# Low-digit one-hots of the counted tiles, first stage: from VectorE to ScalarE

### What does this kernel compute?

```python
def layer0(x):                       # two SAGE convolutions, mean over incoming edges
    deg_inv = where(deg > 0, 1 / max(deg, 1), 0)
    h = relu(x @ W_self1 + (segment_sum(x[src], dst) * deg_inv) @ W_neigh1 + b1)
    return h @ W_self2 + (segment_sum(h[src], dst) * deg_inv) @ W_neigh2 + b2
def layer1(x):                       # a message for each edge
    ef = (relu(edge_attr @ We1 + be1) @ We2 + be2) * sigmoid(edge_weight @ Wt + bt)
    msg = relu(concat([x[src], ef]) @ Wn1 + bn1) @ Wn2 + bn2
    return segment_sum(msg, dst) + x
x = layernorm(x + layer0(x))
out = layernorm(x + layer1(x))
```

### What does the change do?

In the first stage only, ScalarE makes `low_hot`. For each tile it writes the distance |low - column| with one activation; then one activation over the five tiles, in place, writes relu(1 - distance). The ring, its size and TensorE's waits stay. ScalarE does this in the slot of the tiles, behind its copy to `hot16` and ahead of its copies of products, its clears and its part of the nodes' work. VectorE leaves its comparison out, and before it makes new keys it waits until ScalarE has read the keys of two chunks before.

```diff
+    distance_ready = sem("distance_ready")
...
+            def low_hots(u):
+                ring, at, own = u // BODY % 2, u % BODY, slice(u % lows, u % lows + TILES)
+                act.wait_ge(keys_ready, u // BODY * KEY_LINKS + 4)
+                wait_for(act, built, plan.unit_of[u - lows + TILES - 1] + 1 if u >= lows else 0)
+                for j in range(TILES):
+                    last = nc.scalar.activation(low_hot[:, (u + j) % lows, :], t.iota[:], ACT.Abs,
+                                                bias=low[:, ring, at + j:at + j + 1], scale=-1.0)
+                last.then_inc(distance_ready, 1)
+                act.wait_ge(distance_ready, u // TILES + 1)
+                nc.scalar.activation(low_hot[:, own, :], low_hot[:, own, :], ACT.Relu,
+                                     bias=t.ones_col[:, 0:1], scale=-1.0).then_inc(low_hot_ready, 1)
...
                     nc.scalar.copy(hot16[:, s % WINDOW_HOTS], hot[:, s % WINDOW_HOTS]).then_inc(hot_halved, 1)
+                for u in tiles_of(units_at[s]) if first else []:
+                    if u % TILES == 0:
+                        low_hots(u)
                 for b in copied_at[s]:
...
             def keys_of(chunk):
                 own, ring = counted[:, chunk % 3], chunk % 2
+                if first:
+                    wait_for(dve, low_hot_ready, (chunk - 1) * (BODY // TILES))
                 dve.wait_ge(counted_in[chunk % 3], 16 * (chunk // 3 + 1))
...
-                if u % TILES == 0:
+                if u % TILES == 0 and not first:
                     wait_for(dve, built, plan.unit_of[u - lows + TILES - 1] + 1 if u >= lows else 0)
                     nc.vector.tensor_tensor(
                         low_hot[:, u % lows:u % lows + TILES, :], t.iota[:].unsqueeze(1).to_broadcast([P, TILES, P]),
                         low[:, ring, at:at + TILES].unsqueeze(2).to_broadcast([P, TILES, P]), ALU.is_equal).then_inc(low_hot_ready, 1)
```

### Where does the old version spend its time?

One profiled execution on the slowest core, in us unless ns is written; L12 is line 12 of the kernel. 1 busy time (PEld: TensorE's weight loads), 2 busy tenths in 40 slices (PEclk: granted clock), 3 DMA queues, 4 the chain that ended last, 5 costly groups with the idle time before them and its releaser, 6 DMA issues.

```text
span 7913.5 us, 107196 instructions
## 1 busy us (share of the span) xinstructions
PE 5990.1 (76%) x32520; PEld 3929.6 (50%) x32520; DVE 5353.4 (68%) x11308; ACT 2436.9 (31%) x2998; POOL 5783.7 (73%) x5857
## 2 busy tenths in 40 slices
PE   5778888888767888887677777777777777777776
PEld 4555555555545555555444444444444444444444
DVE  8999988888645555554476666666666666666666
ACT  2111222222110000000244444444444444444544
POOL 7777776666647777776577777777777777777776
PEclk8889999999878988998788888888888888888888
DMA  4467777888768988999544444444444444444443
GB/s 124 145 206 230 250 255 264 283 277 283 260 210 295 305 304 303 312 311 305 176 126 131 128 133 129 133 130 130 129 136 130 134 133 132 134 135 133 135 134 100
DMA packets 651269, 1523.95 MB, mean 193 GB/s; under 512 B 162961, under 2 KB 346917, under 8 KB 643014
## 3 DMA queue, kind: packets, MB, share of 16 engines
q1 hardware_dynamic: 463491, 1133.19, 42.7%
q0 software_dynamic: 187200, 383.76, 17.0%
HBM read 1374.92 MB, written 141.47 MB: 192 GB/s over the span
## 4 chain that ended last, share of the span: by engine, by line
POOL 38%; issue 12%; DMA 0%; PE 0%; DVE 0%; ACT 0%; POOLq 0%; SPq 0%; DVEq 0%; ACTq 0%
POOL messages_rows L1708 38%; DMA messages_rows<-y_d,src_idx 0%; DVE messages_p_msg L1901 0%; PE messages_p_msg L1786 0%; PE messages_win L1747 0%; PE messages_p_hid L1780 0%; POOLq L1705 0%; ACT messages_gate L1822 0%; DMA messages_sums<-in_message_base 0%; PE messages_win L1548 0%; ACT messages_product L1831 0%; DVE messages_parts L1895 0%; PE messages_win L1765 0%; DVE messages_piece_stats L1563 0%; DVE messages_hot L1916 0%
## 5 line engine op out<-in xcount | busy, mean ns | idle before, releaser
L1708 POOL DMA_INDIRECT messages_rows<-y_d,src_idx x3125 | 3043.0, 974 | 1001.4 <-issue 948.5
L1112 POOL DMA_INDIRECT sum_x_rows<-in_x,sum_x_edges x1525 | 1577.2, 1034 | 621.0 <-issue 432.9
L1112 POOL DMA_INDIRECT sum_z_rows<-z_d,sum_z_edges x1200 | 1162.1, 968 | 477.4 <-issue 347.9
L1786 PE MATMUL messages_p_msg<-Wm_e,messages_gated 128*128 128x128 f32 x6250 | 1013.8, 329 | 498.9 <-DVE messages_below L1911 498.4
L1786 PEld LDWEIGHTS messages_p_msg<-Wm_e,messages_gated 128*128 128x128 f32 x6250 | 936.8, 237 | 878.1 <-issue 876.8
L1901 DVE TENSOR_TENSOR messages_p_msg<-messages_p_msg,messages_rows 128x1024 f32<-128x1024 f32 x391 | 481.4, 1231 | 1214.5 <-DMA messages_rows<-y_d,src_idx 1023.9
L1216 PE MATMUL sum_x_build<-sum_x_key_hot,sum_x_low_hot 128*128 128x490 bf16 (+2 forms) x2900 | 826.9, 371 | 304.6 <-DVE sum_x_counts L1412 290.9
L1818 ACT ACTIVATE messages_parts<-messages_p_msg 128x1024 bf16<-128x1024 f32 x391 | 400.1, 1023 | 1815.0 <-DVE messages_p_msg L1901 1815.0
L1236 PE MATMUL sum_z_p_loaded<-sum_z_split,sum_z_counts 128*128 128x384 bf16 x2744 | 797.0, 348 | 152.9 <-DMA sum_z_split<-z_parts_d 147.7
L1798 PE MATMUL messages_p_edge<-messages_hid,We 128*128 128x512 f32 x1564 | 812.2, 645 | 0.0
L1236 PE MATMUL sum_x_p_prod<-sum_x_split,sum_x_counts 128*128 128x385 bf16 x2744 | 690.9, 344 | 103.7 <-DMA sum_x_split<-x_parts_d 78.4
(11 more groups left out here) (273 smaller groups left out, 9064.1 us busy)
## 6 DMA issues: line engine op xcount, KB each, us to landing
sum_x_split<-x_parts_d SPq DMA_DIRECT2D x392, 675.5 KB
sum_z_split<-z_parts_d SPq DMA_DIRECT2D x392, 675.5 KB
messages_when<-in_edge_weight SPq DMA_DIRECT2D x391, 512.0 KB, 4.0
messages_attr<-in_span_attr SPq DMA_DIRECT2D x391, 256.0 KB, 4.3
counts_d<-sum_x_counts SPq DMA_DIRECT2D x392, 224.0 KB
sum_z_counts<-counts_d SPq DMA_DIRECT2D x56, 1568.0 KB
messages_rows<-y_d,src_idx POOLq DMA_INDIRECT x3125
sum_x_rows<-in_x,sum_x_edges POOLq DMA_INDIRECT x1525
```

What stands on the lines that cost most here:

```text
L1112: nc.gpsimd.indirect_dma_start(out=rows[:, s % depth, j, :], out_offset=None, in_=table, in_offset=bass.IndirectOffsetOnAxis(ap=edges[:, b ...
L1708: nc.gpsimd.indirect_dma_start(out=rows[:, g % SPAN_DEPTH, j, :], out_offset=None, in_=d["y"], in_offset=bass.IndirectOffsetOnAxis(ap=src_ ...
L1786: last = nc.tensor.matmul(p_msg[:, j * P:(j + 1) * P], gated[:, g % SPAN_GATEDS, j * P:(j + 1) * P], t.Wm_e[:], start=True, stop=True)
```

### How fast was the old version?

| | |
|---|---|
| time, median of 3 | 7919.87 us (7901.61 to 7921.28) |
| the profiled execution's own time | 7915.53 us |
| its span in the profile | 7913.5 us |
| mean granted TensorE clock | 0.872 |
| busy, PE / VectorE / ScalarE / GpSimd, us | 5990.1 / 5353.4 / 2436.9 / 5783.7 |
| the same as a share of the span | 76% / 68% / 31% / 73% |

### What happened to the run time?

New time over old: 0.9983, so close to no change.

The changed kernel takes 7905.48 us (median of 18 runs, 7886.14 to 7915.56) against 7918.31 us before (18 runs): a ratio of 0.9983, 95% interval 0.9976 to 0.9991. That is 13 us faster, 0.17%.

A forecast was written before the change was run, and what follows sets the result against it. GpSimd bounds the first stage to about 1,000 us, then TensorE and VectorE handing over banks. Of 143 us shorter bank waits, under a 184 us ceiling, 85 us were taken, ScalarE's 710 us hidden: 7,835 us, range 7,770 to 7,920.

The forecast's parts named there:

- The saving on VectorE, 85 us: First stage, second half: 261 us of comparisons leave VectorE, a little over half there; 85 us taken as the gain.
- That taking work off VectorE gives nothing up to about 1,000 us: First stage's early part: GpSimd bounds it, with 147 gathers in 200 us; VectorE, 92% busy, sets nothing.
- The bank waits shrink: Second half of first stage: TensorE's 175 waits for a free bank shrink by up to 0.8 us each, 143 us.
- GpSimd's ceiling: First stage: the gain can be at most GpSimd's 184 us of waiting for TensorE's windows.
- ScalarE's amount of work, 710 us: First stage: distances at 300 ns and a relu at 730 ns, 2.2 us per five tiles, some 710 us in all.
- This should stay hidden: ScalarE's added work costs no time: busy about 110 of 200 us, and a slot ahead of TensorE.
- The way to the other side: ScalarE, working in order, delays the next window's copy: 0.45 us in 305 slots, 137 us, ending near 7,970 us.

### Why was the prediction right or wrong?

The direction was right and the amount wrong: 85 us were forecast, 13 were measured. The time lies inside the stated range, but in the band (within 0.3%) that was given a chance of 0.15. The main cause is ScalarE's order of work. In the changed kernel its distances and relus stand ahead of the casts of `x`, the clears of `counts` and the copies of products, and the engines that need those wait 132 us for them where they waited 15. With ScalarE's one-hots moved behind these three, and nothing else changed, the kernel took 7843.5 us against 7908.7 before, 65 us faster, and the three waits came back to 18 us. So the order alone accounts for 52 of the 72 us that were missing.

For the first two points below, these are the waits of TensorE in the trace of the kernel before, for the additions that free a bank and for gathered rows (us in total, times, longest), from 0 to 1,000 us:

```profile
PE sum_x_build L1216 <- DVE sum_x_counts L1412: 176.5, 112, 6.7
...
PE sum_x_win L1200 <- DMA sum_x_rows<-in_x,sum_x_edges: 14.9, 5, 4.6
```

and from 1,000 to 2,150 us, where none for gathered rows is left:

```profile
PE sum_x_build L1216 <- DVE sum_x_counts L1412: 114.4, 64, 6.7
```

- **The saving on VectorE, 85 us: right in its sum, by luck in its place.** With the comparison taken off VectorE and given to nobody, the kernel took 7837.8 us against 7924.1, 86 us less. The prediction put the whole saving behind the first 1,000 us, from TensorE's 175 waits for a free bank and a little over half of the comparisons. Behind 1,000 us lie only 64 of those waits and 132 of the 320 comparisons, and in the traces 60 us were won by slot 140 of 305, which begins before 1,000 us, and 40 us from there to slot 300.
- **That taking work off VectorE gives nothing up to about 1,000 us, because GpSimd sets the pace there: wrong.** GpSimd was at work nearly all the time, but TensorE hardly waited for it: 14.9 us for gathered rows in those 1,000 us, against 176.5 us for VectorE's additions. GpSimd's own pace depends on VectorE, too. The mean gather fell from 1034 to 992 ns, 64.5 us over 1,525 gathers. With ScalarE's load added and the comparison still on VectorE it was 1030 ns, without the comparison 987 to 995 ns in four kernels. In the trace of before, 394 gathers that ran more than 0.1 us beside a comparison took 1.141 us on average, the others 0.997; the difference times 394 is 57 us. In the first 1,000 us a gather fell from 1.054 to 0.994 us with the change (734 and 751 gathers). How much of the time gained comes from the shorter gathers is not shown.
- **The bank waits shrink: right, but most of it came back as other waits.** They fell by about 120 us. The same matmul, `build`, then waited 84 us for the one-hots and 11 us longer for the keys' one-hots: what it waited for VectorE and ScalarE together over the first 2,150 us went from 303 us only to 278, against 225 with ScalarE's one-hots behind its other work and 202 with nobody making them. GpSimd's ceiling, the 184 us that it waited for windows, was not approached: over the stage these waits rose from 186 to 228 us, while with nobody making one-hots they fell to 137.5 us.
- **ScalarE's amount of work, 710 us: right.** It was 733 us. A distance took 388 ns and not 300, but the five overlap and take 1.57 us together; the relu took 828 ns. The Trainium skill, "ScalarE: Activation LUTs", Rules for kernel authors, budgets about 0.3 us an activation and 0.83 ns an element, which makes an estimate of 406 ns and 831 ns. The trace agrees with that for one instruction; five in a row took less than five times that, because they overlap.
- **"This should stay hidden": the step that failed.** It rested on a busy share (110 of 200 us, measured 90 to 151 between 200 and 2,000 us) and on a lead of one slot. The share came out, and the lead belongs to the one-hots. Neither says anything about the short pieces of work behind them in the same queue, which have no such lead: a product, a clear or a cast is soon waited for when it comes late (132 us in all, against 15). ScalarE's load alone, beside an unchanged VectorE, cost 61 us; without VectorE's comparison, 68 us, with TensorE waiting for none of it past the first 15 tiles.
- **The way to the other side: the right mechanism, with the wrong victim.** The prediction named work late in ScalarE's one queue and priced it at 137 us, through the copy that the next window needs. That copy stands ahead of the one-hots, and TensorE's wait for it moved only from 47 to 50 us. It was the products, clears and casts that came late, at a price of 61 to 68 us for the whole load.

Part of the price arises in the first 40 slots, where the casts of `x` come late: with VectorE making the one-hots there and ScalarE from slot 40 on, the kernel took 7872.8 us against 7908.7, 36 us faster instead of 13, although it gave up VectorE's saving in those slots. That the rest belongs to the products and clears was not tested by itself. What also stays open is why some 20 us remain between the better order (0.8% faster) and no one-hots at all (1.1% faster), two intervals that overlap only at their ends; TensorE's 77.5 us of waits for the one-hots are a candidate that was not tested. That the gathers lengthen because of the comparison is shown; by which path inside the chip is not. The Trainium skill, "GPSIMD Engine Reference", Specifications, says that GpSimd shares its SBUF interfaces with VectorE, with contention from VectorE instructions that have two inputs in SBUF; the comparison is one of these, and the trace agrees, with 1.141 against 0.997 us.

### What carries over to other kernels?

An engine that is half idle can still be the wrong place for new work: in an in-order queue, work that is wanted a slot later should stand behind the short pieces that are wanted at once, and moving it there was worth some 50 us here. Before moving work, list what stands behind it in the new queue, who waits for each, and how soon. An engine that is busy all the time does not set the pace while nobody waits for its results: GpSimd looked like the limit of the first 1,000 us, and TensorE waited 14.9 us for its rows there. And an engine that seems to go at its own speed may be slowed by its neighbour's instruction: look at the spread of its durations beside what runs at the same time.

### What did the runs show of the hardware?

- An indirect gather issue took 0.94 us at its shortest, and 1.141 us on average where it overlapped VectorE's 128x640 comparison of two SBUF operands, against 0.997 us elsewhere. Where it overlapped the subtraction of two 128x896 operands in SBUF (46 gathers) it was 1.264 us.
- Five activations of 128x128 that follow each other took 1.57 us, though each one's record is 386 ns long: they start about 0.30 us apart ((1.57 - 0.386) / 4). The sum of the records overstates them by 0.36 us in each set.
